# A recommendation tower on one core: one-hot look-ups, pair banks and a wait of VectorE on its own work, put in another order

**Profiler page.** One profiled execution on the slowest core, in us unless ns is written; L12 is line 12 of the kernel. 1 busy time (PEld: TensorE's weight loads), 2 busy tenths in 40 slices (PEclk: granted clock), 3 DMA queues, 4 the chain that ended last, 5 costly groups with the idle time before them and its releaser, 6 DMA issues.

```text
span 398.7 us, 14763 instructions
## 1 busy us (share of the span) xinstructions
PE 346.8 (87%) x6232; PEld 320.2 (80%) x6232; DVE 252.5 (63%) x990; ACT 228.2 (57%) x503; POOL 281.8 (71%) x294
## 2 busy tenths in 40 slices
PE   0876849999899899969999799997999799997867
PEld 0766839998799789968899689996899689996666
DVE  1999955892779357971769427891669627860720
ACT  2556273755577285742758255763848456763843
POOL 4887777777777777777777777777777777772150
PEclk9998988999999999998999999999999999999989
DMA  8974252254223522224222422235222322121000
GB/s 265 362 248 137 75 160 83 65 148 115 55 56 80 166 57 55 76 71 155 55 57 77 159 66 57 55 82 164 56 53 80 98 76 55 50 61 34 3 14 3
DMA packets 20065, 37.71 MB, mean 95 GB/s; under 512 B 7136, under 2 KB 8864, under 8 KB 20000
## 3 DMA queue, kind: packets, MB, share of 16 engines
q0 software_dynamic: 9152, 17.90, 17.2%
q1 hardware_dynamic: 8864, 15.98, 12.2%
q10 hardware_dynamic: 1984, 2.89, 2.5%
HBM read 35.88 MB, written 0.01 MB: 90 GB/s over the span
## 4 chain that ended last, share of the span: by engine, by line
PE 43%; POOL 18%; SPq 17%; issue 8%; ACT 6%; DMA 5%; DVE 1%
POOL rows L421 18%; SPq L328 16%; PE pair_ps L476 10%; PE mlp_ps L488 9%; PE fill_ps L460 6%; PE fill_ps L461 6%; PE mlp_ps L507 5%; DMA work<-dense_d 4%; ACT et L598 3%; PE fill_ps L443 3%; ACT work L360 2%; PE fill_ps L499 2%; DMA ids_sb<-ids_d 1%; DVE work L360 1%; PE mlp_ps L516 1%
## 5 line engine op out<-in xcount | busy, mean ns | idle before, releaser
L421 POOL DMA_INDIRECT rows<-tbl_d,ids_sb x272 | 273.9, 1007 | 87.0 <-issue 80.7
L460 PE MATMUL fill_ps<-one_hot,table_hi 128*128 128x256 f32 x720 | 183.4, 294 | 14.6 <-DVE one_hot L709 14.6
L709 DVE TENSOR_SCALAR one_hot<-hot_ids 128x256 fp32r<-128x256 f32 x720 | 169.0, 304 | 27.2 <-PE fill_ps L461 26.4
L461 PE MATMUL fill_ps<-one_hot,table_lo 128*128 128x256 f32 x720 | 178.8, 288 | 0.0
L460 PEld LDWEIGHTS fill_ps<-one_hot,table_hi 128*128 128x128 f32 x720 | 141.6, 197 | 16.2 <-issue 14.1
L461 PEld LDWEIGHTS fill_ps<-one_hot,table_lo 128*128 128x128 f32 x720 | 141.7, 197 | 0.2
L360 DVE COPY work<-pair_ps 26x112 f32<-26x112 f32 x208 | 53.8, 259 | 96.3 <-PE pair_ps L476 93.8
L360 ACT COPY work<-pair_ps 26x112 f32<-26x112 f32 (+1 forms) x304 | 72.1, 237 | 61.7 <-PE pair_ps L476 58.4
L586 ACT COPY et<-fill_ps 128x512 f32<-128x512 f32 (+1 forms) x80 | 79.6, 1121 | 2.7 <-PE fill_ps L443 2.4
L598 ACT COPY et<-fill_ps 128x512 f32<-128x512 f32 x40 | 47.2, 1227 | 37.7 <-PE fill_ps L461 32.8
L476 PEld LDWEIGHTS pair_ps<-et 128*26 128x26 f32 x4096 | 44.8, 103 | 20.0 <-issue 11.4
(11 more groups left out here) (27 smaller groups left out, 65.2 us busy)
## 6 DMA issues: line engine op xcount, KB each, us to landing
hot_ids<-ids_hot_d SPq DMA_DIRECT2D x34, 256.0 KB, 3.8
rows<-tbl_d,ids_sb POOLq DMA_INDIRECT x272
work<-tbl_d SPq DMA_DIRECT2D x4, 640.0 KB, 4.4
work<-tbl_d SPq DMA_DIRECT2D x4, 512.0 KB, 7.4
hot_ids<-ids_hot_d ACTq DMA_DIRECT2D x6, 256.0 KB, 9.2
w_sb<-w_d ACTq DMA_DIRECT2D x5, 256.0 KB
w_sb<-tbl_d SPq DMA_DIRECT2D x1, 640.0 KB, 4.1
w_sb<-tbl_d SPq DMA_DIRECT2D x1, 512.0 KB, 12.1
```

The source lines that it names most:

```text
L421: nc.gpsimd.indirect_dma_start(out=rows[:, t, c, :], out_offset=None, in_=tables[f], in_offset=bass.IndirectOffsetOnAxis(ap=ids_sb[:, tile ...
L460: nc.tensor.matmul(to, table_hi[:, CHUNK_AT[k] + c, :], hot, start=(c == 0), stop=False)
L461: last = nc.tensor.matmul(to, table_lo[:, CHUNK_AT[k] + c, :], hot, start=False, stop=(c == CHUNKS_OF[k] - 1))
L709: last = nc.vector.tensor_scalar(one_hot[:, (first + c - c0) % ONE_HOT_RING, :], ids, float(c), None, ALU.is_equal)
```

**Timings so far.**

| what | value |
|---|---|
| median of three executions | 405.79 us |
| profiled execution: its own time / its span | 400.6 / 398.7 us |
| mean granted TensorE clock | 0.974 of full speed |
| busy: TensorE matmuls, GpSimd, VectorE, ScalarE | 346.8, 281.8, 252.5, 228.2 us |
| TensorE before layer 1, waiting for the DMA of the dense inputs | 15.5 us in 6 waits |
| GpSimd before its indirect DMAs, between two instructions ("issue") | 80.7 us |
| TensorE waiting for one-hots | 14.6 us in 4 waits, the longest 11.0 us |

**Task.**

```python
# BATCH 2048, 27 features, embedding width 128, fp32 throughout
e = jnp.stack([tbl_f[ids[:, f]] for f in range(27)], axis=1)      # 2048 x 27 x 128
z = jnp.einsum('bfd,bgd->bfg', e, e)[:, tril_i, tril_j]           # 351 products of pairs
h = jnp.concatenate([z, dense_ctx], axis=1)                       # 351 + 16 dense inputs
h = jnp.maximum(h @ W_top1 + b_top1, 0.0)                         # 367 -> 512
h = jnp.maximum(h @ W_top2 + b_top2, 0.0)                         # 512 -> 256
y = h @ W_top3                                                    # 256 -> 1
```

**Patch.** The list of steps is cut finer. A fill of two hot tables becomes a step for its first table and one for its second; a pair bank becomes two halves of 8 rows per strip; layer 1 becomes two parts of two output banks each. Between the halves of pair banks 2 and 3 stands the first table of the next fill, between those of bank 0 layer 1's second part, and between those of bank 1 a cold fill. VectorE waits, before each half table of one-hots, until the half table before it has been counted as made.

```diff
+        first = [[("first", g, j)] for j in range(len(hot_fills(g)))]
         hot = [("hot", g, j) for j in range(len(hot_fills(g)))]
         cold = [[("cold", g, t, j) for j in range(len(cold_fills(g)))] for t in range(GROUP_TILES)]
+        fill = [a + [b] for a, b in zip(first, hot)]
+        half = [("half", g, bank) for bank in range(PAIR_BANKS)]
         if g == 0:
-            steps += hot[:3] + cold[0] + hot[3:] + [("pairs", g, 0)] + cold[1][:2] + [("pairs", g, 1)] + cold[1][2:]
+            steps += sum(fill[:3], []) + cold[0] + sum(fill[3:], []) + [half[0], ("pairs", g, 0)] + cold[1][:2]
+            steps += [half[1], cold[1][2], ("pairs", g, 1)] + cold[1][3:]
         else:
             b = g - 1
-            steps += [hot[0]] + ([("layer3", b - 1)] if b > 0 else [])
-            steps += [("pairs", b, 2), hot[1], ("pairs", b, 3), hot[2]] + cold[0][:2] + [hot[3]] + cold[0][2:4]
-            steps += hot[4:] + cold[0][4:] + [("layer1", b), ("pairs", g, 0)] + cold[1][:2]
-            steps += [("layer2", b, 0), ("pairs", g, 1)] + cold[1][2:]
+            steps += fill[0] + ([("layer3", b - 1)] if b > 0 else [])
+            for bank in (2, 3):
+                steps += [("half", b, bank)] + first[bank - 1] + [("pairs", b, bank), hot[bank - 1]]
+            steps += cold[0][:2] + fill[3] + cold[0][2:4] + sum(fill[4:], []) + cold[0][4:]
+            steps += [("layer1", b, 0), half[0], ("layer1", b, 1), ("pairs", g, 0)] + cold[1][:2]
+            steps += [("layer2", b, 0), half[1], cold[1][2], ("pairs", g, 1)] + cold[1][3:]
...
-    return steps + [("pairs", LAST, 2), ("layer2", LAST - 1, 1), ("pairs", LAST, 3), ("layer3", LAST - 1)]
+    return steps + [("half", LAST, 2), ("pairs", LAST, 2), ("layer2", LAST - 1, 1), ("half", LAST, 3),
+                    ("pairs", LAST, 3), ("layer3", LAST - 1)]
...
                     wait_count(dve, hot_used, parts_in_the_way(first + c1 - c0))
+
+                    wait_count(dve, hot_made, part)
                     for c in range(c0, c1):
                         last = nc.vector.tensor_scalar(one_hot[:, (first + c - c0) % ONE_HOT_RING, :], ids,
                                                        float(c), None, ALU.is_equal)
```

More of the change, by code:

```diff
@@ L444, in transposes, with look_up @@
                 last.then_inc(cold_full, 1)
-            def look_up(step):
+            def look_up(step, tables):
                 _, g, j = step
-                k0, n = hot_fills(g)[j]
+                k0 = hot_fills(g)[j][0]
                 bank = fill_bank(step)
-                for k in range(k0, k0 + n):
+                for k in tables:
                     if all(N_HOT[i] <= k for i in range(g)):
@@ L463, in look_up, with row_pairs @@
                         last.then_inc(hot_used, 1)
-            def row_pairs(step):
+            def row_pairs(step, rows):
                 _, g, bank = step
@@ L472, in row_pairs @@
                 wait_moved(pe, BANK[step] - 1)
-                for r in range(BANK_ROWS):
+                for r in rows:
                     for s in range(STRIPS):
@@ L478, in row_pairs, with layer1 @@
                             et[:, row, 0:FEATURES - 1], et[:, row, 1:FEATURES], start=True, stop=True)
-                last.then_inc(pair_full, 1)
-            def layer1(g):
+                if rows[-1] == BANK_ROWS - 1:
+                    last.then_inc(pair_full, 1)
+            def layer1(g, part):
                 if g == 0:
@@ L485, in layer1 @@
                 wait_count(pe, y_done, g)
-                for m in range(K2):
+                for m in (2 * part, 2 * part + 1):
                     for c in range(CHUNKS):
@@ L489, in layer1 @@
                                                 start=(c == 0), stop=(c == CHUNKS - 1))
-                    if m % 2 == 1:
-                        last.then_inc(h1_full, 1)
+                last.then_inc(h1_full, 1)
             def layer1_last(t):
@@ L537, in _ @@
             for step in STEPS:
-                if step[0] == "hot":
-                    look_up(step)
+                if step[0] in ("first", "hot"):
+                    fill = ("hot", *step[1:])
+                    k0, n = hot_fills(step[1])[step[2]]
+                    look_up(fill, range(k0, k0 + 1) if step[0] == "first" else range(k0 + 1, k0 + n))
                 elif step[0] == "cold":
                     transposes(step)
-                elif step[0] == "pairs":
-                    row_pairs(step)
+                elif step[0] in ("half", "pairs"):
+                    bank = ("pairs", *step[1:])
+                    row_pairs(bank, range(0, BANK_ROWS // 2) if step[0] == "half" else range(BANK_ROWS // 2, BANK_ROWS))
                 elif step[0] == "layer1":
-                    layer1(step[1])
+                    layer1(step[1], step[2])
                 elif step[0] == "layer2":
@@ L659, in _ @@
                 elif step[0] == "layer1":
-                    if step[1] == 0:
+                    if step[1:] == (0, 0):
                         act.wait_ge(w_in, 16 * N_W)
-                    for m in range(K2):
+                    for m in (2 * step[2], 2 * step[2] + 1):
                         relu1(step[1], m)
```

**Estimate beforehand.** From about 100 us TensorE was taken to set the pace, each group costing a fixed chain before layer 1 plus TensorE's work from there to bank 3's end. 405.8 + 12 (table) + 1.5 (clock) - 2.5 (rests) gave 416.5 us, range 407 to 424.

**After the run.** Slower: a run takes 4.5% more time than it did.

| what | before | after |
|---|---|---|
| median of ten executions | 399.99 us | 415.09 us |
| lowest and highest | 395.16 and 410.99 us | 411.91 and 417.27 us |
| profiled execution: own time / span | 400.6 / 398.7 us | 413.5 / 411.7 us |
| mean granted TensorE clock, profiled | 0.974 | 0.963 |

The ratio after to before is 1.045, 95% interval 1.0405 to 1.0495: slower. It is larger than the ratio of the medians, 1.038, because every ratio here leaves out executions that lie more than 1.5% above the fastest of their kernel, and these are five of the ten of the kernel before (401.19 to 410.99 us) and none of the kernel after. At 4.5% the change costs about 18 us.

What follows compares the result with a forecast made beforehand.

Steps and rivals of the forecast that it cites:

- The table, 12 us: Third fill's first table, now ahead of bank 3's end: 2.0 us longer in each of six groups, 12 us more.
- A fixed stretch from the end of bank 3 to layer 1: Bank 3's moves, SyncE's issues and the landing: a chain of 19.1 us a group that TensorE's work does not shorten.
- It only lengthens the idle before layer 1: TensorE behind bank 3: work taken from there only adds idle before layer 1; six groups wait, 15.5 us in all.
- The clock, 1.5 us: Layer 1 after longer idles: slow form usual, 7.13 against 5.45 us; 1 to 2 us over the median.
- The rests, 2 to 3 us back early: VectorE's waits may help early, where GpSimd's gathers set the pace: 2 to 3 us back, little cost.
- The step that failed: Early part: GpSimd's gathers set the pace at 2.02 us against 0.94 us later, and VectorE's rests may help.
- The rival that had the rests win back up to 7 us in 68 gathers: First 100 us: rests free GpSimd, up to 7 us; shorter bursts hold the clock; about 408 us; within 2% had 0.30.
- Splitting banks is worth nothing by itself: Between layer 1's start and bank 3's end: splitting banks and layer 1 only moves work inside, worth nothing.

**Why the prediction was right, and where its terms were off.**

**Main cause, shown.** The change moved one look-up table of 2.0 us on TensorE from behind the end of pair bank 3 to ahead of it. That end starts a chain of ScalarE's moves and SyncE's DMA issues, 18.2 to 18.5 us long, to which layer 1 is bound; TensorE's work behind bank 3 is hidden in it, work ahead of it is not. With only that table put back behind bank 3 the changed kernel took 398.4 us, the time of the kernel before; with only that table moved the kernel before took 426.3 us, 7.2% more. Of the 18 us that the change cost, some 12 us are the table itself, and the rest is TensorE's clock, which fell at layer 1 in four of six groups instead of two.

**The table, 12 us (six groups, 2.0 us each): right, as far as the clock can be taken out.** Where the clock did not fall, the stretch from layer 1 to the end of bank 3 took 26.2 us before, 27.9 us in the changed kernel, and 28.3 us with the table moved alone and the idle before layer 1 removed: 1.7 to 2.1 us a group, 10 to 12.5 us in six. Span times mean granted clock takes the slow stretches out roughly. It is 398.1 us for the changed kernel (mean of 12 executions) and 386.5 us with the table put back (mean of 4), 11.6 us apart. With the table moved alone it is 402.3 us; the kernel before came on that chip to 386.5 us in its two executions of some 398 us and to 389.9 us over all seven, so 12.4 to 15.8 us apart. The measure keeps a part of what the clock costs: two executions of the same kernel before, of 397.2 and 412.0 us, come to 385.1 and 394.9 us.

**A fixed stretch from the end of bank 3 to layer 1, which TensorE's work does not shorten: right.** It stayed at 18.2 to 18.5 us in every kernel that left ScalarE's order alone. When ScalarE copied the output row first, ahead of the moves of two fills, it fell to 16.35 us, and the changed kernel came down to 397.0 us.

**"It only lengthens the idle before layer 1": wrong.** The idle was 15.5 us in six waits before and 16.3 us after, not 12 us more. In the group looked at, TensorE's work behind bank 3 ended 15.4 us after it instead of 15.9 us, although a table of 2 us had left. TensorE now reached the next PSUM fills before ScalarE had emptied the ring. Here are the eight transposes behind that table and the look-up that follows, before:
```profile
164.42 1.04 PE L443 MATMUL fill_ps<-ident,rows 128*128 128x128 f32 x8
165.21 0.36 PE L460 MATMUL fill_ps<-one_hot,table_hi 128*128 128x256 f32 x1
```
From their first start to the look-up they took 0.79 us. In the kernel after they stand in two parts with a wait of 0.62 us before the second and one of 0.31 us before the look-up, and take 2.15 us (166.15 to 168.30 us). That is 1.36 us of the 1.5 us that went into this stretch again: 0.93 us are the two waits, and the rest comes with the cut in the run of transposes.

**The clock, 1.5 us for layer 1 at the lower clock in more groups: mis-sized.** Lost to the lower clock, by the difference of span and span times clock, are some 15 us in the changed kernel and about 9 us in the executions of the kernel before near its 397 us. So the term is 5 to 6 us, and it explains most of why the whole is 18 us and not 12. That it goes when the idle before layer 1 goes is shown: with the idle taken away (2.4 us in all) the clock row shows no fall among the groups, and the kernel with the table moved alone went from 426.3 us to 398.7 us on another chip, 28 us for 13 us of chain (2.2 us in each of six groups). The groups got shorter with it, so whether the idle or the length of the group counts is open. That a longer idle brings it is not shown: in the changed kernel the clock fell with 2.45 and 2.79 us of idle in two groups and did not with 2.77 us in another. The two levels are 1.2 and 2.4 GHz; a stretch of layer 1 took 7.13 us where it fell and 5.45 us where it did not. The Trainium skill, in "TensorE: Matmul & The Clock Gate", section "HAM oscillation — how this bites in real kernels", describes this pattern, a loop that waits for a DMA once each turn and starts each turn at the lower clock; the trace agrees for four of six groups here, and for five of six with the table alone, though the waits are some 3 to 5 us in the page's example and were 2.09 to 3.39 us in these four groups.

**The rests, 2 to 3 us back early: wrong.** With the rests alone the kernel took 0.5% more, interval -0.4% to +1.4%. GpSimd's gathers were no shorter (mean 1019 ns against 1007 ns), and layer 1 first started at 88.8 us against 88.5 us. The step that failed is that the gathers' early 2.0 us came from VectorE's uninterrupted one-hots: with the rests the 68 gathers of the first 100 us took 1085 ns in the mean, against 1092 ns, and one at 29.10 us still took 2.23 us. What they do come from was not tried. The rival that had the rests win back up to 7 us in 68 gathers had its size from nowhere in its two rows (2.02 and 0.94 us, times 68, are 73 us); the means of before, 1092 ns in the first 100 us and 978 ns from 100 to 200 us, would give 8 us.

**"Splitting banks is worth nothing by itself": right for the ratio, open for the clock.** With the table put back, halves and rests together gave a ratio of 1.0 (0.992 to 1.008). Beside the idle they seem to matter: the table moved alone gave a ratio of 1.072, with halves and rests 1.045, intervals apart, though on different chips; without the idle both forms agree within 2 us. Which of the two did it is open: halves without rests gave 1.052, which overlaps both.

The predicted 416.5 us stands beside 415.09 us, and that closeness is luck: it came from a median of 405.8 us for the kernel before, of three executions; ten gave 399.99 us. The rise was forecast at 11 us and measured at 15 us by the medians, 18 us by the ratio: too high a start hid too small a term for the clock and a gain from the rests that did not come.

**What to carry to other kernels.**

Find the instruction whose end starts the next chain of transfers, here the last of a bank's matmuls, and put nothing ahead of it that could stand behind it: work behind it is hidden as long as the chain is the longer of the two, work ahead of it is paid in full, once each turn of the loop. A wait of 2 to 3 us in each turn can cost more than itself: here most of the falls of TensorE's clock went away with it. Before interleaving work to fill such a wait, look at what stands in the queue of the engine that ends it: here two copies of a few hundred nanoseconds stood behind 2.2 us of unrelated moves, and putting them first was worth as much as the whole change had cost.

**What the runs showed of the hardware.**

- Small differences in order came with large ones in time while the clock fell: two kernels whose TensorE work differed only in how the same matmuls were cut and in VectorE's rests were 11 us apart by their medians (426.3 and 415.1 us, on different chips) while TensorE idled 2.7 us a group, and within 2 us (398.7 and 397.0 us, on one chip) with most of that idle gone.
- Waiting for its own last write before each half table cost VectorE 0.62 us for four halves, 0.16 us each (5.23 against 4.61 us for 20 one-hots).
- SyncE issues the 14 small moves inside SBUF in 10.8 us, 0.77 us each; issued by GpSimd, 14 such moves of the last group were busy for 512 ns each. The Trainium skill, in "Trainium Kernel Development and Optimization", section "Key Constraints", says that issuing from several engines at once saves only the sequencer's issue time. In this chain it is that time that counts, the last landing adding 2.3 us (issued at 180.20 us, layer 1 at 182.53 us); no run here split the moves of the inner groups.
